# Node sums of a one-pass graph attention kept in three PSUM banks, and a scan moved within its step

### What is the reference?

```python
q = (nfeat @ Wq.T).reshape(n, HEADS, HEAD_DIM) / SCALING
k = (nfeat @ Wk.T).reshape(n, HEADS, HEAD_DIM)
v = (nfeat @ Wv.T).reshape(n, HEADS, HEAD_DIM)
attn = jnp.einsum('ehd,ehd->eh', k[src], q[dst])
attn = attn + attn_bias
m = jax.ops.segment_max(attn, dst, num_segments=n)
a = jnp.exp(attn - m[dst])
s = jax.ops.segment_sum(a, dst, num_segments=n)
a = a / s[dst]
out = jax.ops.segment_sum(v[src] * a[:, :, None], dst, num_segments=n)
return out.reshape(n, FEAT) @ Wo.T
```

### Which lines change?

- The sums of a node tile gather in one of three PSUM banks, chosen by the tile number modulo 3. `pair_sum` no longer starts from zero; its bank comes from a table in registers.
- After every pair TensorE clears the bank of the next tile with a product of a zero row (280 columns, bf16), and ScalarE copies the bank of the tile before to `acc` (`before_out`, 128x280). VectorE's `pair_add` is gone, and so is GpSimd's clearing of `acc`.
- The rescaling (`group_rescale`) now works on the bank itself, at the end of step r = 2; the first `pair_sum` of a group waits for it ("scaled").
- `tile_maxima` stands behind `pair_weigh` in step r = 0 and no longer ahead of it.
- The turned scores move from bank 6 to a part of bank 7 (`JT`); small tables for the banks are computed once.

```diff
+            def before_out(v):
+                if v % U == 0:
+                    _, at = nc.values_load_multi_w_load_instructions(
+                        before_at[:, v:v + U], engines=[ET.Activation], min_val=SUMS, max_val=SUMS + 1024,
...
+                if v > 0:
+                    act.wait_ge(s_("a_sum"), v)
+                    act.wait_ge(s_("a_copy"), v)
+                act.copy(acc[:, ds(held_to[v % U] * ACCW, WW)], PSA[:, bass.ds(held_at[v % U], WW)]
+                         ).then_inc(s_("a_copy"), 1)
...
                 if joined and r == 2:
                     rescale_out(g)
+                if 0 <= s - LAG < NP:
+                    before_out(s - LAG)
...
             def pair_sum(v):
+                if v % (U // 2) == 0:
+                    _, held_now[:] = nc.values_load_multi_w_load_instructions(
+                        rows4[:, 2 * v:2 * v + U], engines=[ET.PE], min_val=0, max_val=SUMS + 1024,
...
                 pe.wait_ge(s_("a_weigh"), v + 1)
                 pe.wait_ge(s_("a_tail"), v + 1)
-                if v > 1:
-                    pe.wait_ge(s_("a_add"), v - 1)
-                ps = PS[4 + v % 2][:, 0:WW]
-                pe.matmul(ps, ohr[:, v % OHR, 0], sums_in[:, v % 2, 0], start=True, stop=False)
-                pe.matmul(ps, ohr[:, v % OHR, 1], sums_in[:, v % 2, 1], start=False, stop=True
-                          ).then_inc(s_("a_sum"), 1)
+                if v % GP == 0:
+                    joined_to(pe, "scaled", v // GP + 1)
+                ps = PSA[:, bass.ds(held_now[2 * (v % (U // 2)) + 1], WW)]
+                pe.matmul(ps, ohr[:, v % OHR, 0], sums_in[:, v % 2, 0], start=False, stop=True,
+                          skip_group_check=True)
+                pe.matmul(ps, ohr[:, v % OHR, 1], sums_in[:, v % 2, 1], start=False, stop=True,
+                          skip_group_check=True).then_inc(s_("a_sum"), 1)
+                if v > 0:
+                    pe.wait_ge(s_("a_copy"), v)
+                pe.matmul(PSA[:, bass.ds(held_next[v % U], WW)], bpick[0:1, P:2 * P], bpick[0:1, 0:WW], start=True, stop=True)
...
-            def pair_add(v):
...
-                dve.wait_ge(s_("a_sum"), v + 1)
-                to = acc[:, ds(tile * ACCW, WW)]
-                dve.tensor_tensor(to, to, PS[4 + v % 2][:, 0:WW], ALU.add).then_inc(s_("a_add"), 1)
+            def group_rescale(g):
+                v = g * GP
+                at = dve.value_load(rows4[:, 2 * v + 1:2 * v + 2], min_val=SUMS, max_val=SUMS + 1024)
+                joined_to(dve, "Fs", g + 1)
...
+                kept = PSA[:, bass.ds(at, VW)].rearrange("p (h d) -> p h d", d=HW)
+                dve.tensor_tensor(kept, kept, Fs[:, :, None].to_broadcast([P, H, HW]), ALU.mult
+                                  ).then_inc(j_sem["scaled"], 1)
...
                 if s < NP:
                     pair_score(s)
-                if joined and r == 0:
-                    tile_maxima(g)
                 if joined and r == 1:
                     group_shares(g)
                 if 0 <= s - LAG < NP:
                     pair_weigh(s - LAG)
-                if s - LAG - 1 >= 0:
-                    pair_add(s - LAG - 1)
+                if joined and r == 0:
+                    tile_maxima(g)
+                if 0 <= s - LAG < NP:
+                    if (s - LAG) % GP == 0:
+                        group_rescale((s - LAG) // GP)
```

More of the change, by code:

```diff
@@ L240, in gnn_kernel @@
         iota_f = sb("iota_f", [P, 512])
+        next_at = iota_f[0:1, P:P + NP].bitcast(I32)
         dstl = sb("dstl", [P, T])
-        rows4 = sb("rows4", [1, 4 * T], I32)
+        rows4 = sb("rows4", [1, 4 * T + P // 2], I32)
         bs_row = [rows4[:, 0:T], rows4[:, T:2 * T]]
@@ L250, in gnn_kernel @@
         kz3 = kz.rearrange("p (t c) -> p t c", c=2)
-        assert 2 * T2 + NK <= 3 * T
+        before_at = rows4[:, T + 2 * T2 + NK:T + 2 * T2 + NK + NP]
+        assert T + 2 * T2 + NK + NP <= 4 * T + P // 2
+        tile_slot = rows4[:, 0:T].rearrange("p (v c) -> p v c", c=2)
         tile_end = sb("tile_end", [1, NB], I32)
@@ L295, in gnn_kernel @@
         dg = spare[:, 7 * P + 2 * FW:8 * P + 2 * FW]
-        assert X_CUT > 0 and SLOTS_KV * KW + 8 * P + 2 * FW <= NG_ROWS + 2 * NWT * P + NB * D
+        before_tile = spare[0:1, 8 * P + 2 * FW:8 * P + 2 * FW + NP].bitcast(I32)
+        assert X_CUT > 0 and SLOTS_KV * KW + 8 * P + 2 * FW + NP <= NG_ROWS + 2 * NWT * P + NB * D
         raw = A[:, :]
@@ L326, in gnn_kernel @@
         prod_row = gru[0:1, 0:T]
+        third, rest3 = gru[0:1, 0:NP].bitcast(I32), gru[0:1, NP:2 * NP].bitcast(I32)
         sums_in = workf[:, :].rearrange("p (s j n) -> p s j n", s=2, j=2)
@@ L352, in gnn_kernel @@
         PS = [PSA[:, 512 * i:512 * (i + 1)] for i in range(8)]
+        SUMS = 512 * 4
+        LAST_SUMS = SUMS + 512 * ((NB - 1) % 3)
+        JT = PS[7][:, 256:256 + P]
         kf = S[0:1, 0:T2]
@@ L497, in _ @@
                     pool.dma_start(G[:, r, 0:MW], tab_m[bass.ds(first[u], P), :]).then_inc(p0.rows[r], 16)
-            pool.wait_ge(s_("n1_a"), NB)
-            pool.memset(acc[:, :], 0.0).then_inc(s_("acc_0"), 1)
             pool.wait_ge(tabs, 16 * NB)
@@ L514, in _ @@
                                         ).then_inc(kv_in[slot // 2], 16)
-            pool.wait_ge(s_("a_add"), NP)
+            pool.wait_ge(s_("a_red"), NP)
             pool.iota(iota_w, [[1, GW]], base=0, channel_multiplier=0).then_inc(s_("b_iota"), 1)
@@ L613, in _ @@
             joined_to(sp, "F", GROUPS)
+            sp.wait_ge(s_("a_copy"), NP - U + 1)
             sp.dma_start(X[:, X_CUT:], tab_x[:, X_CUT:]).then_inc(s_("x_back"), 16)
@@ L749, in pair_tail @@
                 act.copy(sums_in[:, v % 2, :, VW:], ty[:, g % 2, at:at + 2, :]).then_inc(s_("a_tail"), 1)
+            def before_out(v):
+                if v % U == 0:
+                    _, at = nc.values_load_multi_w_load_instructions(
+                        before_at[:, v:v + U], engines=[ET.Activation], min_val=SUMS, max_val=SUMS + 1024,
+                        skip_runtime_bounds_check_because="the table holds the three banks of sums",
+                        bass_reorder=False)
+                    _, to = nc.values_load_multi_w_load_instructions(
+                        before_tile[:, v:v + U], engines=[ET.Activation], min_val=0, max_val=NB - 1,
+                        skip_runtime_bounds_check_because="the column is clamped when the table is made",
+                        bass_reorder=False)
+                    held_at[:], held_to[:] = at, to
+                if v > 0:
[3 more added lines that the diff above has]
+                         ).then_inc(s_("a_copy"), 1)
+            held_at, held_to = [], []
             def factors(g):
@@ L782, in nodes_out @@
                     joined_to(act, "flag", g)
-                act.mul(turned_n, PS[6][:, 0:P], BIG / P).then_inc(j_sem["nodes"], 1)
+                act.mul(turned_n, JT, BIG / P).then_inc(j_sem["nodes"], 1)
             act.wait_ge(s_("x_tail"), 16)
-            for s in range(-3, NP + LAG + 2):
+            act.wait_ge(s_("a_tab"), 2)
+            for s in range(-3, NP + LAG):
                 g, r = s // GP - 1, s % GP
@@ L804, in _ @@
                     rescale_out(g)
+                if 0 <= s - LAG < NP:
+                    before_out(s - LAG)
+            act.wait_ge(s_("a_sum"), NP)
+            act.wait_ge(s_("a_copy"), NP)
+            act.copy(acc[:, (NB - 1) * ACCW:NB * ACCW], PSA[:, LAST_SUMS:LAST_SUMS + WW]).then_inc(s_("a_copy"), 1)
             def n2_turned(b, r, turn):
@@ L1070, in pair_pick @@
                           ).then_inc(s_("a_pick"), 1)
+            held_now, held_next = [], []
             def pair_sum(v):
+                if v % (U // 2) == 0:
+                    _, held_now[:] = nc.values_load_multi_w_load_instructions(
+                        rows4[:, 2 * v:2 * v + U], engines=[ET.PE], min_val=0, max_val=SUMS + 1024,
+                        skip_runtime_bounds_check_because="tiles are clamped and the slots come from the tiles",
+                        bass_reorder=False)
+                if v % U == 0:
+                    _, held_next[:] = nc.values_load_multi_w_load_instructions(
+                        next_at[:, v:v + U], engines=[ET.PE], min_val=SUMS, max_val=SUMS + 1024,
+                        skip_runtime_bounds_check_because="the table holds the three banks of sums",
+                        bass_reorder=False)
                 pe.wait_ge(s_("a_weigh"), v + 1)
                 pe.wait_ge(s_("a_tail"), v + 1)
-                if v > 1:
-                    pe.wait_ge(s_("a_add"), v - 1)
-                ps = PS[4 + v % 2][:, 0:WW]
-                pe.matmul(ps, ohr[:, v % OHR, 0], sums_in[:, v % 2, 0], start=True, stop=False)
-                pe.matmul(ps, ohr[:, v % OHR, 1], sums_in[:, v % 2, 1], start=False, stop=True
-                          ).then_inc(s_("a_sum"), 1)
+                if v % GP == 0:
[8 more added lines that the diff above has]
```

(70 more changed lines are left out.)

### Where does the old version spend its time?

The page is one execution under the profiler, slowest core; times in us unless marked ns, Lnnn a source line. Parts: engine busy times, 40 slices in busy tenths (PEclk is TensorE's granted clock), DMA queues, the critical chain, the costliest instruction groups (busy, mean ns, idle before and its releaser), DMA issues.

```text
span 3345.0 us, 48467 instructions
## 1 busy us (share of the span) xinstructions
PE 2567.2 (77%) x10109; PEld 1609.4 (48%) x10111; DVE 1950.6 (58%) x5629; ACT 944.1 (28%) x2558; POOL 1292.7 (39%) x1595
## 2 busy tenths in 40 slices
PE   1057777775997877777777776777769999989998
PEld 1034444343775655555555554323336665446654
DVE  5856666764664348888888887777760004550003
ACT  1012222221001345555555541355520003550000
POOL 0747777776552045555555540000002220003443
PEclk7568878888998989999999996677889998999998
DMA  3044432223883156666655561133324541007886
GB/s 108 0 121 108 111 106 96 101 97 114 259 258 118 49 167 158 159 158 160 158 157 158 159 146 74 56 125 124 127 91 143 148 141 55 1 1 231 264 280 221
DMA packets 311980, 443.78 MB, mean 133 GB/s; under 512 B 178514, under 2 KB 217392, under 8 KB 310998
## 3 DMA queue, kind: packets, MB, share of 16 engines
q0 software_dynamic: 100144, 332.85, 33.0%
q1 hardware_dynamic: 207640, 105.25, 11.4%
q10 hardware_dynamic: 3982, 3.24, 0.3%
HBM read 326.29 MB, written 121.27 MB: 134 GB/s over the span
## 4 chain that ended last, share of the span: by engine, by line
PE 46%; DVE 20%; issue 11%; DMA 10%; POOL 8%; ACT 4%; SPq 2%; DVEq 0%; POOLq 0%; ACTq 0%
PE PSA L981 16%; DMA tab_m<-arena,posi 6%; POOL tab_m L484 5%; PE PSA L1078 5%; PE PSA L1079 4%; DVE S L1760 4%; PE PSA L1068 3%; PE PSA L1069 3%; PE PSA L936 3%; PE PSA L961 3%; DMA arena<-tab_m 2%; PE PSA L1184 2%; DVE S L1761 2%; PE PSA L1186 1%; DVE work L1651 1%
## 5 line engine op out<-in xcount | busy, mean ns | idle before, releaser
L527 POOL DMA_DIRECT2D arena<-tab_A x375 | 201.4, 537 | 1085.7 <-PE PSA L981 618.6
L512 POOL DMA_INDIRECT arena<-tab_kv,srci x464 | 438.7, 945 | 368.2 <-DVE work L1651 266.5
L484 POOL DMA_INDIRECT tab_m<-arena,posi x464 | 452.5, 975 | 181.0 <-issue 94.3
L1008 PE MATMUL PSA<-arena,ohT 128*128 x928 | 361.8, 481 | 44.0 <-DVE arena L1431 25.3
L1431 DVE TENSOR_SCALAR arena<-PSA,rec 128x256 f32<-128x256 f32 x464 | 223.9, 483 | 174.1 <-DMA tab_m<-arena,posi 161.8
L673 ACT COPY ohT<-PSA 128x128 f32<-128x128 f32 x464 | 123.0, 265 | 626.5 <-PE PSA L999 619.3
L981 PE MATMUL PSA<-arena 128*128 128x384 f32 x1000 | 274.6, 438 | 6.8 <-DMA arena<-tab_A 6.8
L981 PE MATMUL PSA<-arena,Q 128*128 128x384 f32 (+1 forms) x1000 | 276.9, 436 | 2.6 <-DMA arena<-tab_A 1.3
L1184 PE MATMUL PSA<-S 128*128 128x320 bf16 x544 | 204.5, 376 | 95.8 <-DVE S L1761 58.8
L1760 DVE TENSOR_SCALAR S<-gru,cells 128x640 bf16<-128x640 f16 x544 | 209.7, 386 | 79.4 <-PE PSA L1186 76.8
L1078 PE MATMUL PSA<-work,S 128*128 128x280 f32 x464 | 182.0, 476 | 88.1 <-issue 59.8
(11 more groups left out here) (358 smaller groups left out, 4501.4 us busy)
## 6 DMA issues: line engine op xcount, KB each, us to landing
arena<-tab_A POOLq DMA_DIRECT2D x375, 320.0 KB
tab_A<-arena SPq DMA_DIRECT2D x125, 320.0 KB, 2.1
arena<-tab_m SPq DMA_DIRECT2D x224, 129.0 KB, 3.4
arena<-tab_m POOLq DMA_DIRECT2D x224, 129.0 KB
cells<-tab_m SPq DMA_DIRECT2D x544, 1.0 KB
rec<-tab_rec SPq DMA_DIRECT2D x464, 6.5 KB
tab_m<-arena,posi POOLq DMA_INDIRECT x464
arena<-tab_kv,srci POOLq DMA_INDIRECT x464
```

Of the source, the lines that this page charges most:

```text
L484: pool.indirect_dma_start(tab_m[0:E, :], bass.IndirectOffsetOnAxis(ap=posi[:, t:t + 1], axis=0), G[:, t % GR, :MW], None, bounds_check=E - ...
L512: pool.indirect_dma_start(arena[:, slot * KW:(slot + 1) * KW], None, tab_kv, bass.IndirectOffsetOnAxis(ap=srci[:, t:t + 1], axis=0)).then_ ...
L527: pool.dma_start(AB[:, i % NA, :], tab_A[i % NK // NB, i % NB]).then_inc(ab_in[i % NA], 16)
L1008: pe.matmul(PS[4 + r % PR][:, 0:D], ohT[:, r % 4, :], X[:, ds(tile * D, D)], start=True, stop=True).then_inc(s_("send_sel"), 1)
```

### How fast was the old version?

| | before |
|---|---|
| median of 3 runs | 3344.83 us (3344.5 to 3352.2) |
| the profiled execution | 3346.67 us |
| its span in the profile | 3345.0 us |
| mean granted TensorE clock | 0.879 of full speed |
| busy TensorE / VectorE / ScalarE / GpSimd | 77% / 58% / 28% / 39% |
| a group of 8 pairs in the attention, by the timeline | 27.54 us (L1078 at r = 0 starts at 1682.85 and 1710.39 us) |

### What happened to the run time?

Change in run time: +4.1%.

| | before | changed |
|---|---|---|
| median | 3346.65 us (4 runs) | 3482.82 us (4 runs, 3480.37 to 3491.09) |
| ratio of the runs, 95% interval | | 1.0409, 1.0387 to 1.0431 |
| span of the profiled execution | 3345.0 us | 3489.4 us |
| granted TensorE clock, 1250 to 2020 us | 0.93 | 0.82 |
| first to last pair sum, in the profile | 779.8 us | 924.9 us |

The change costs 136 us, 4.1%. All of it lies in the attention: from the start of the first pair sum to that of the last, the profiled executions differ by 145 us, and their spans by 144 us.

What follows compares the result with a forecast made beforehand. The prediction took a TensorE-ScalarE loop, not VectorE, to pace the plain steps. A loss of 0.9 us less a gain of 0.2 us, over 29 groups, added about 20 us: 3365 us, range 3342 to 3387 us.

Steps and rivals of the forecast that it cites:

- the sum of 0.7 us a group: Three steps around a group's maxima: 0.9 us lost at r = 2 less 0.2 us gained, for 29 groups.
- the wait of a group's first sum: At r = 2, the sum waits for factor and rescaling until about 1554.95 us instead of 1554.05, losing 0.9 us.
- A loop between TensorE and ScalarE sets the plain step, and the copy fits beside it.: Plain attention steps: ScalarE's copy, about 0.4 us, fits in its 1.05 us of idle time a step.
- The change leaves that loop as it is.: Plain attention steps: the new work fits beside the loop, so nothing is bought in five of eight steps.
- The clearing gives back some 0.15 us at r = 0.: At r = 0, the clearing in front of the sum takes 0.15 us off the gain, leaving 0.2 us a group.
- Weighing ahead of the scans gains 0.4 us.: At r = 0, the sum no longer waits 0.40 us for the weighing, before the clearing's share is taken off.

### Why was the prediction wrong?

The direction was right and the size was not: 20 us slower were forecast, and 136 us were measured (3482.82 against 3346.65 us, ratio 1.0409).

The step that failed is the sum of 0.7 us a group, where 4.7 us were measured (136 us over 29 groups). The prediction priced the wait of a group's first sum rightly, at 0.9 us. It counted the clearing product as 0.15 us at one step, where it is 0.37 us at three, and put three terms at nothing: the later start of every sum, ScalarE's register loads, and the time that TensorE spends at its lower clock.

The main cause is that the change put serial work into the three steps around a group's maxima, where TensorE is on the path, and slowed the start of every sum besides. Where idle products hold TensorE's clock at its higher level in both kernels, the changed one still takes 97.9 us more (3400.61 against 3302.73 us), 3.4 us for each of 29 groups. By the intervals between sums, that is per group:

| cost at the higher clock | us a group | shown by |
|---|---|---|
| the clearing product, on the path at three steps | 1.1 | 0.37 us at two of the steps, added alone or taken out alone; the third counted alike |
| the wait for the rescaled bank | 1.0 | 1.50 against 0.47 us from the product ahead of the factor to the sum |
| ScalarE's sixteen register loads behind the factor, beyond that wait | 0.8 | 3.80 to 3.02 us when they are spread |
| a later start of each sum whose bank comes from a register | 0.9 | the rest: 0.16 us in five steps, 0.07 in a sixth |
| the scans behind the weighing | -0.4 | 4.04 to 3.65 us, with the clearing out; not moved alone |

These add up to 3.4 us, since the fourth line is what the others leave. The wait and the loads begin at the same factor and run side by side, so how their 1.8 us are split depends on the order in which they are taken. The other 38 us (136 less 98) are TensorE's lower clock: from the first to the last sum of the attention it holds 113 us in the kernel before and 334 us in the changed one. The added clearing alone brings it to 216 us, the added wait alone to 154.

Point by point:

- *A loop between TensorE and ScalarE sets the plain step, and the copy fits beside it.* Right. ScalarE's copy took 0.38 us and lies between the tail and the turned one-hots, off the loop. The clearing fits too, but barely: added alone it leaves the plain step at 2.66 us, while TensorE's idle time in front of the sum falls from 0.40 to 0.03 us.
- *The change leaves that loop as it is.* Wrong: 2.82 us a step instead of 2.66. From the end of the tail to the start of the sum it is 0.24 us instead of 0.10. The clearing does not do it: the kernel before with the clearing added stays at 2.66 us, the changed kernel without it at 2.82. In the trace the wait for the tail stands on an instruction of TensorE's queue of its own in both kernels. Before, the sum's load of weights started 0.03 us after that wait ended; now an operation on registers stands between them, for a product whose bank is in a register, and it is 0.14 us. That this costs the 0.16 us a step fits, but no run tried it by itself.
- *The clearing gives back some 0.15 us at r = 0.* Mis-sized: 0.37 us, and it is on the path in three steps of a group, not in one. Added to the kernel before by itself it made 3417.9 us (ratio 1.0207), with its part of the clock.
- *The first sum of a group waits for the factor and the rescaling, a loss of 0.9 us that nothing absorbs.* Right in mechanism and nearly in size: 1.03 us at the higher clock. The kernel before with this wait alone took 3385.16 us; its groups without any time at the lower level took 27.19 us, against 26.08 us without the wait and with the clock held up, 1.11 us more. Yet taking the wait, and the rescaling with it, out of the changed kernel gave nothing back (3480.31 us), since ScalarE's loads ended almost at the same time; with the loads spread as well, it took 3433.3 us.
- *Weighing ahead of the scans gains 0.4 us.* Right in size: 0.39 us net, though no run moved the scans alone. The clearing's 0.37 us ate it, so the interval into r = 0 is 4.02 us where it was 4.04.
- What the prediction left out: the register loads, which stand in the diff and in no row of busy time, and the clock. Time added around the maxima is paid for again where the products behind it run at the lower level: 1.30 us where the same two took 0.74.

The Trainium skill ("TensorE: Matmul & The Clock Gate", section "HAM oscillation — how this bites in real kernels") prices such a stretch at its length times one half. For the 221 us that the changed kernel has more (334 less 113), that is an estimate of 110 us. The runs here show 38 us more for the clock, and for each kernel by itself 43 us of an estimated 57 and 82 us of an estimated 167. The measurements decide, and they lie below the page's price.

### What carries over to other kernels?

When work leaves a busy engine, look first at whether that engine sets the pace: here VectorE was busy for 85 us less from the first to the last sum, and no plain step got shorter. Look for new serial work in the steps where one engine alone is on the path, and count register loads and waits there like work, though no row shows them as busy. When taking away one delay gives nothing back, look for a second one that ended just before it.

### What did the runs show of the hardware?

- Eight products of no use per group in a stretch where TensorE waits 2.2 us made the kernel before 1.3% faster (3302.73 us, ratio 0.987, 0.985 to 0.989), and eleven made the changed one 82 us faster. In both the clock had fallen around that idle time and stayed up once it was filled (granted 0.93 to 1.00 and 0.82 to 1.00 in the attention).
- Sixteen register loads from SBUF left ScalarE idle for 2.27 us in front of its copy. They are two instructions of eight values with very different times, 1.76 and 0.55 us; why the first takes three times as long stays open. Loaded one at a time, a value of the same two tables took 0.28 and 0.27 us, and two in front of every copy cost nothing that the intervals show. TensorE's load of eight values at r = 6 took 0.59 us and does not show in its interval either (2.82 us, as in the plain steps).
- One clearing product of 280 bf16 columns with a single row of weights took 0.37 us of TensorE's path at the higher clock. The two f32 products of a sum beside it start 0.57 us apart.
